# An earlier wait for the weight loads, and a new order of the small operations and weight splits ahead of the v tiles

## The chip, the cores and the metric

The kernel runs on the 8 cores of one Trainium2 chip, one sequence of 512 tokens on each, with no exchange between cores. The metric is device time in microseconds (us) of the slowest core. A core has five engines with an instruction queue each, which work in order and wait for each other by semaphores: TensorE (matmul), VectorE, ScalarE, GpSimd and SyncE (which only issues DMA transfers here).

## The reference

The model is one layer: a token tower, then attention and a feed-forward layer with weights and activations rounded to 8 bits, each with a residual and a normalisation ahead of it. Cut to what matters:

```python
x = emb_table[ids] * sqrt(128) + positional_encoding          # 512 tokens, 128 wide; transposed
xc = causal_conv3(x) + conv_b
y0 = concat(x,  softmax_over_channels(x)  @ spos0)            # per time step
y1 = concat(xc, softmax_over_channels(xc) @ spos1)
h = concat(y0, y1)                                            # (512, 512)

u = layernorm(h)
h = h + attention(u)       # its own normalisation with gamma, beta; q, k, v, causal softmax, o_proj, + u
h = h + ffn(layernorm(h))  # per-row 8-bit rounding of x and w, integer product, bias
```

## The kernel before, in words

The 512 rows of h stand in four tiles of 128 partitions: tile 0 is x, 1 its extension, 2 the convolution, 3 the extension of the convolution. Products that must be exact to 32-bit rounding are made from three terms: each operand is split into a high part (rounded by a copy) and a low part (the difference), and TensorE adds high*high, high*low and low*high.

The weights are multiplied with each other first. `qk` is the product of the q and k weights, `vo` that of the v and o weights; each is 512 by 512, loaded in four chunks of 128 rows (`raw_qk`, `raw_vo`), with both weights of a chunk side by side. For a v/o chunk c, ScalarE makes the high part of both halves (`weight_hi`, `wvo_hi_ready`), VectorE the low part of the o half (`wo_lo_part`), and GpSimd, which waits for that, the low part of the v half (`wv_lo_part`, L329). TensorE runs `vo_first(c, term)`, two matmuls each for output tiles 0 and 1, then `vo_chunk(c)` for output tiles 2 and 3, with the transposes of z (`z_t`) between the chunks, then `v_tile(0)` and so on (L769).

Beside this runs the token tower: four gathers of table rows issued by GpSimd, the sum with the positions (`tok_xs`, L988), x transposed, a softmax over the channels (exponentials on ScalarE in `tok_exp_rows`, L454; reciprocal and product on VectorE in `tok_softmax`; transposes on TensorE in `tok_sel`; the product in `tok_ext`), and the same again for the convolution, whose maximum is `tok_conv_max` (L993). Tile 1 of h comes from the first `tok_ext`, tile 3 from the second.

From each finished tile of h VectorE takes statistics (`h_statistics`, `h_means`, L1018). GpSimd turns them into constants in `ln_constants(g)`, for the group of tile 0, that of tiles 1 and 2, and that of tile 3: two small operations for z (L343, L345) and five for u (L346 to L353), each on 128 by 1 or 128 by 2 elements. VectorE needs the z constants for `normalise` (L1023); the u constants are used by GpSimd's own `residual`.

Each engine's program is a list written out by hand at the end of its block, and what stands in it runs in that order. SyncE issues the first loads at once, then waits for the third gather and issues the fourth q/k chunk, the four v/o chunks, gamma and beta. The first matmuls of TensorE are a warm-up on constants (L646).

Of the kernel before, what the change touches and what calls it, by code (L numbers as in the profile page):

```python
# [19 lines left out]
ALU = mybir.AluOpType  # L20
# [4 lines left out]
P = 128  # L25
T = 512
E = 128
NT = T // P
TAPS = 3
PAD = TAPS - 1  # L30
EPS = 1e-5
# [8 lines left out]
PT_BLOCKS = NT * (NT + 1) // 2  # L40

LN_GROUPS = (slice(0, 1), slice(1, 3), slice(3, 4))
LN_STEPS = 7
LATE = (0, 1, 2, 3)
LAST = LATE[-1]
WARM_UPS = 34
# [12 lines left out]
def program(nc, x_idx, emb, pos, conv_w, conv_b, spos, wqk, wvo, gamma, beta, ffn_w, ffn_b, out):  # L59
    with ExitStack() as ctx:  # L60
        def sb(name, shape, dt=F32):
            return ctx.enter_context(nc.sbuf_tensor(name, shape, dt))

        def sem(name):
            return ctx.enter_context(nc.semaphore(name))
# [48 lines left out]

        st_h = sb("st_h", [P, NT, 6])
        mv_h = sb("mv_h", [P, NT, 2])
        ln = sb("ln", [P, LN_STEPS, NT])
        z = sb("z", [P, NT, T])
        zt = sb("zt", [P, 2, NT, P])
        zt_hi = sb("zt_hi", [P, NT, T], F32R)  # L120
# [19 lines left out]
        q_bf = sb("q_bf", [P, NT, T], BF16)  # L140
        q_t = sb("q_t", [P, NT, T], BF16)

        vz, scale_z, ve, r1, scale_u, mr, bias_u = (ln[:, i, :] for i in range(LN_STEPS))
        hsum, sqsum, fve, fr, amax, fxs, yguard, finv = (fsm[:, i, :] for i in range(8))

        acc = [ctx.enter_context(nc.psum_tensor(f"acc{i}", [P, T], F32)) for i in range(4)]
# [35 lines left out]
        wvo_hi_ready = sem("wvo_hi_ready")  # L182
        wvo_lo_ready = sem("wvo_lo_ready")
        wo_lo_ready = sem("wo_lo_ready")
        qk_ps = sem("qk_ps")
        qk_hi_ready = sem("qk_hi_ready")
        qk_lo_ready = sem("qk_lo_ready")
# [24 lines left out]

        h_stats = sem("h_stats")
        h_moments = sem("h_moments")
        ln_step = sem("ln_step")
        z_ready = sem("z_ready")
        z_ps = sem("z_ps")
        zt_ready = sem("zt_ready")
# [38 lines left out]
        last_ready = sem("last_ready")  # L257
        passed = {nc.gpsimd: sem("pool_passed"), nc.vector: sem("dve_passed")}

        block = ctx.enter_context(nc.Block())  # L260

        def lone_wait(eng, semaphore, value):

            eng.wait_ge(semaphore, value)
            eng.sem_inc(passed[eng], 1)


        @block.sync
        def _(sp):
            def pair(dst, src, c, loaded):  # L270
                sp.dma_start(dst[:, c, :, :], src[c * P:(c + 1) * P, :, :]).then_inc(loaded[c], 16)

            sp.dma_start(raw_qk[:, 0, 0, :], wqk[0:P, 0, :]).then_inc(q0_loaded, 16)
            sp.dma_start(idx[:, :], x_idx).then_inc(idx_loaded, 16)
            sp.dma_start(raw_qk[:, 1, 0, :], wqk[P:2 * P, 0, :]).then_inc(q1_loaded, 16)
            sp.dma_start(raw_qk[:, 1, 1, :], wqk[P:2 * P, 1, :]).then_inc(qk_loaded[1], 16)
            sp.dma_start(raw_qk[:, 2, 0, :], wqk[2 * P:3 * P, 0, :]).then_inc(q2_loaded, 16)
            sp.dma_start(raw_qk[:, 2, 1, :], wqk[2 * P:3 * P, 1, :]).then_inc(qk_loaded[2], 16)
            sp.dma_start(pos_sb[:, :, :], pos.rearrange("(j p) e -> p j e", p=P)).then_inc(pos_loaded, 16)
            sp.dma_start(conv_f[:, :, :], conv_w).then_inc(conv_loaded, 16)  # L280
            sp.dma_start(conv_bias[:, :], conv_b.rearrange("(p a) -> p a", a=1)).then_inc(conv_loaded, 16)
            sp.dma_start(spos_f[:, :, :], spos).then_inc(conv_loaded, 16)
            sp.wait_ge(gathered[2], 16)
            pair(raw_qk, wqk, 3, qk_loaded)
            for c in range(NT):
                pair(raw_vo, wvo, c, vo_loaded)
            sp.dma_start(gam[:, :], gamma).then_inc(affine_loaded, 16)
            sp.dma_start(bet[:, :], beta).then_inc(affine_loaded, 16)
            sp.wait_ge(wk_lo_ready, NT)
            sp.wait_ge(wq_lo_ready, NT)  # L290
            sp.dma_start(raw_f[:, :, :], ffn_w.rearrange("(c p) n -> p c n", p=P)).then_inc(fw_loaded, 16)
            sp.dma_start(fb_bc[:, :], ffn_b.rearrange("(a n) -> a n", a=1).to_broadcast([P, T]))\
              .then_inc(fb_loaded, 16)

            for n, ready, value in ((0, out_ready, 1), (2, third_ready, 1), (1, out_ready, 2)):
                i = LATE[n]
                sp.wait_ge(ready, value)
                sp.dma_start(out[cols(i), :], f[:, i, :]).then_inc(stored, 16)
            sp.wait_ge(stored, (NT + 1) * 16)
# [3 lines left out]
        def _(pool):  # L303
# [22 lines left out]
            def wv_lo_part(c):  # L326

                pool.wait_ge(wo_lo_ready, c + 1)
                pool.tensor_tensor(wvo_lo[:, c, 0, :], raw_vo[:, c, 0, :], wvo_hi[:, c, 0, :].bitcast(F32),  # L329
                                   ALU.subtract).then_inc(wvo_lo_ready, 1)  # L330

            def ln_constants(g):

                rows = LN_GROUPS[g]
                n = g * LN_STEPS  # L340
                m, v = mv_h[:, rows, 0], mv_h[:, rows, 1]
                lone_wait(pool, h_moments, rows.stop)
                pool.tensor_scalar(vz[:, rows], v, 1.0 + EPS, EPS * EPS, ALU.mult, ALU.add).then_inc(ln_step, 1)  # L343
                pool.wait_ge(ln_step, n + 1)
                pool.tensor_tensor(scale_z[:, rows], vz[:, rows], minus_half[:, rows], ALU.pow).then_inc(ln_step, 1)  # L345
                pool.tensor_scalar(ve[:, rows], v, 1.0, EPS, ALU.mult, ALU.add).then_inc(ln_step, 1)  # L346
                pool.wait_ge(ln_step, n + 3)
                pool.tensor_tensor(r1[:, rows], ve[:, rows], minus_half[:, rows], ALU.pow).then_inc(ln_step, 1)
                pool.wait_ge(ln_step, n + 4)
                pool.tensor_scalar(scale_u[:, rows], r1[:, rows], 1.0, 1.0, ALU.mult, ALU.add).then_inc(ln_step, 1)  # L350
                pool.tensor_tensor(mr[:, rows], m, r1[:, rows], ALU.mult).then_inc(ln_step, 1)
                lone_wait(pool, ln_step, n + 6)
                pool.tensor_scalar(bias_u[:, rows], mr[:, rows], -1.0, 0.0, ALU.mult, ALU.add).then_inc(ln_step, 1)  # L353

            def residual(i):

# [46 lines left out]

            constants()
            gather()
            for c in range(NT):
                wv_lo_part(c)
            ln_constants(0)
            ln_constants(1)
            ln_constants(2)  # L410
            pool.wait_ge(ln_step, len(LN_GROUPS) * LN_STEPS)
            for i in range(NT):
                residual(i)
            ffn_weight_max()
# [18 lines left out]
        def _(act):  # L433
# [3 lines left out]
            def weight_hi(raw, hi, c, loaded, ready):  # L437
                act.wait_ge(loaded[c], 16)
                copy(hi[:, c, :, :], raw[:, c, :, :]).then_inc(ready, 1)
# [137 lines left out]
            wq_hi(3, qk_loaded[3])  # L577
            tok_sel(0)
            weight_hi(raw_vo, wvo_hi, 0, vo_loaded, wvo_hi_ready)
            weight_hi(raw_vo, wvo_hi, 1, vo_loaded, wvo_hi_ready)  # L580
            tok_exp_rows(1, tok[0][:, :].rearrange("p (j e) -> p j e", j=NT))
            tok_ext(0)
            weight_hi(raw_vo, wvo_hi, 2, vo_loaded, wvo_hi_ready)
            weight_hi(raw_vo, wvo_hi, 3, vo_loaded, wvo_hi_ready)
# [49 lines left out]
        def _(pe):  # L634
# [90 lines left out]

            def vo_first(c, term):

                pe.wait_ge(*((wvo_hi_ready, c + 1), (wo_lo_ready, c + 1), (wvo_lo_ready, c + 1))[term])
                l, r = ((wvo_hi, wvo_hi), (wvo_hi, wvo_lo), (wvo_lo, wvo_hi))[term]
                for j in range(2):  # L730
                    ins = pe.matmul(vo_bank[j][:, :], l[:, c, 0, cols(j)], r[:, c, 1, :],
                                    start=(c == 0 and term == 0), stop=(c == NT - 1 and term == 2))
                    if c == NT - 1 and term == 2:
                        ins.then_inc(vo_ps, 1)
# [148 lines left out]
            qk_last(QK_ORDER)  # L883
            vo_first(0, 0)
            vo_first(0, 1)
            vo_first(1, 0)
            vo_first(0, 2)
            vo_first(1, 1)
            tok_sel(1)
            vo_first(1, 2)  # L890
            vo_first(2, 0)
            vo_first(2, 1)
            vo_first(3, 0)
            vo_first(2, 2)
            tok_ext(1)
            vo_first(3, 1)
            vo_first(3, 2)
            vo_chunk(0)
            z_t(0)
# [40 lines left out]
        def _(dve):  # L940
# [30 lines left out]
            def wq_lo_part(c):  # L971
                dve.wait_ge(wqk_hi_ready, c + 1)
                sub(wqk_lo[:, c, 0, :], raw_qk[:, c, 0, :], wqk_hi[:, c, 0, :]).then_inc(wq_lo_ready, 1)

            def wo_lo_part(c):
                dve.wait_ge(wvo_hi_ready, c + 1)
                sub(wvo_lo[:, c, 1, :], raw_vo[:, c, 1, :], wvo_hi[:, c, 1, :]).then_inc(wo_lo_ready, 1)
# [41 lines left out]

            def normalise(i):  # L1020

                dve.wait_ge(ln_step, LN_STEPS * (0, 1, 1, 2)[i] + 2)
                dve.tensor_scalar(z[:, i, :], h[:, i, :], mv_h[:, i, 0:1], scale_z[:, i:i + 1],  # L1023
                                  ALU.subtract, ALU.mult).then_inc(z_ready, 1)

# [198 lines left out]
            h_means(1, 0)  # L1224
            wo_lo_part(1)
            tok_softmax(1)
            wo_lo_part(2)
            h_statistics(3, 1)
            tok_sel_lo(1)
            wo_lo_part(3)  # L1230
            qk_lo_part(0)
            qk_lo_part(1)
            h_means(3, 1)
            h_means(3, 2)
            normalise(0)
            qk_lo_part(2)
            h_statistics(4, 3)
# [119 lines left out]
```

## Time and profile before

| | |
|---|---|
| median of 3 runs (lowest, highest) | 92.0 us (91.19, 97.37) |
| the profiled execution | 91.01 us |
| its span, slowest core (core 0) | 89.2 us |
| spans of the 8 cores | 86.7 to 89.2 us |
| busy share of the span: TensorE, VectorE, ScalarE, GpSimd | 89%, 72%, 48%, 47% |

The span goes from a core's first instruction to its last; the time of the execution has 1.81 us more around it. The shares are means over the whole span: where engines wait is seen only in the timelines and in the chain of waits.

### The profile page before, as it was taken

Reading aid. Unit: us, or ns where it says so; the run is one execution under the profiler, and the core shown is the slowest. Engines: PE = TensorE matmul, PEld = TensorE weight load, DVE = VectorE, ACT = ScalarE, POOL = GpSimd, SP = SyncE. Lnnn points to the kernel's source line nnn. Section 1 sums busy time; section 2 is a strip of 40 time slices with the busy share of each in tenths; the row PEclk is TensorE's granted clock in tenths of the full one; section 3 lists DMA queues with packets and bytes.
Section 4 is the critical chain, followed back from the end, with each engine's and each line's share of the span. In section 5 each row is a group of like instructions: output and inputs, shape, how many; then the busy total and the mean of one; then the engine's idle time right before and its main releaser. Section 6 shows DMA issues by size and latency. Waiting matters only on the chain.

```text
span 89.2 us, 1327 instructions; the slowest of 8 cores (86.7 to 89.2 us)
## 1 busy us (share of the span) xinstructions
PE 79.7 (89%) x452; PEld 64.2 (72%) x452; DVE 64.5 (72%) x128; ACT 43.0 (48%) x95; POOL 42.2 (47%) x70
## 2 busy tenths in 40 slices
PE   5995599999999798999999999999999999998700
PEld 5973587768865485878799979889999767864400
DVE  0270879899667778998999299868657737889860
ACT  4240322974989609776082202341268548558200
POOL 5057800002535778889900520029983602677850
PEclk9999999999999999999999999999999999999995
DMA  1899935999999200000000000000000000030045
GB/s 22 285 155 178 323 125 101 220 309 242 279 233 278 110 0 4 0 0 7 7 0 0 0 0 0 0 0 7 0 0 0 0 0 0 0 118 0 0 159 194
DMA packets 4502, 7.49 MB, mean 84 GB/s; under 512 B 976, under 2 KB 2000, under 8 KB 4496
## 3 DMA queue, kind: packets, MB, share of 16 engines
q1 hardware_dynamic: 3936, 6.63, 27.5%
q10 hardware_dynamic: 432, 0.52, 1.6%
q0 software_dynamic: 128, 0.26, 0.9%
q8 instruction: 3, 0.05, 0.2%
q14 instruction: 3, 0.02, 0.1%
HBM read 6.36 MB, written 1.05 MB: 83 GB/s over the span
## 4 chain that ended last, share of the span: by engine, by line
PE 52%; DMA 18%; POOL 8%; issue 7%; ACT 6%; DVE 4%; SPq 1%; DVEq 0%; POOLq 0%
PE acc L639 13%; PE acc L769 13%; DMA raw_vo<-in_wvo 9%; PE tr L795 6%; DMA xs<-in_emb,idx 5%; DMA idx<-in_x_idx 4%; PE acc L866 3%; PE acc L746 3%; PE tok L795 3%; POOL wvo_lo L329 3%; PE acc L822 3%; PE acc L814 3%; PE acc L815 3%; ACT wvo_hi L435 2%; PE tok L758 2%
## 5 line engine op out<-in xcount | busy, mean ns | idle before, releaser
L329 POOL TENSOR_TENSOR wvo_lo<-raw_vo,wvo_hi 128x512 fp32r<-128x512 f32 x4 | 5.2, 1296 | 14.3 <-DVE wvo_lo L942 14.3
L435 ACT ACTIVATE wqk_hi<-acc 128x512 fp32r<-128x512 f32 x8 | 4.8, 598 | 12.9 <-PE acc L639 6.5
L639 PE MATMUL acc<-zt_hi,qk_hi 128*128 128x256 f32 x32 | 9.2, 286 | 0.0
L639 PE MATMUL acc<-zt_hi,qk_lo 128*128 128x256 f32 x32 | 9.0, 281 | 0.0
L639 PE MATMUL acc<-zt_lo,qk_hi 128*128 128x256 f32 x32 | 9.0, 281 | 0.0
L942 DVE TENSOR_TENSOR wqk_lo<-acc,wqk_hi 128x512 fp32r<-128x512 f32 x8 | 5.3, 679 | 3.7 <-ACT wqk_hi L435 3.7
L498 ACT ACTIVATE zt<-tok,bet,gam 128x128 f32<-128x128 f32 x16 | 6.0, 462 | 2.9 <-PE tok L758 2.9
L322 POOL DMA_INDIRECT xs<-in_emb,idx x4 | 4.9, 1216 | 4.1 <-DMA idx<-in_x_idx 3.2
L435 ACT ACTIVATE wqk_hi<-raw_qk 128x512 fp32r<-128x512 f32 x5 | 3.1, 630 | 6.7 <-DMA raw_qk<-in_wqk 6.7
L769 PE MATMUL acc<-vo_hi,zt_hi 128*128 128x512 f32 x16 | 6.4, 399 | 0.0
L715 PE MATMUL acc<-wqk_hi 128*128 128x512 f32 x16 | 4.6, 409 | 2.0 <-DVE wqk_hi L965 1.9
L769 PE MATMUL acc<-vo_hi,zt_lo 128*128 128x512 f32 x16 | 6.3, 397 | 0.0
L769 PE MATMUL acc<-vo_lo,zt_hi 128*128 128x512 f32 x16 | 6.3, 396 | 0.0
L369 POOL TENSOR_SCALAR raw_qk<-raw_qk 128x512 f32<-128x512 f32 x4 | 2.5, 619 | 7.8 <-DVE raw_qk L1198 7.8
L639 PEld LDWEIGHTS acc<-zt_lo,qk_hi 128*128 128x128 f32 x32 | 6.0, 189 | 0.0
L639 PEld LDWEIGHTS acc<-zt_hi,qk_hi 128*128 128x128 f32 x32 | 6.0, 189 | 0.0
L639 PEld LDWEIGHTS acc<-zt_hi,qk_lo 128*128 128x128 f32 x32 | 6.0, 189 | 0.0
L942 DVE TENSOR_TENSOR wqk_lo<-raw_qk,wqk_hi 128x512 fp32r<-128x512 f32 x8 | 5.3, 689 | 0.1
L389 POOL TENSOR_TENSOR raw_qk<-raw_qk,fb_bc 128x512 f32<-128x512 f32 x4 | 5.1, 1280 | 0.4 <-DVE raw_vo L1087 0.4
L435 ACT ACTIVATE wvo_hi<-raw_vo 128x1024 fp32r<-128x1024 f32 x4 | 4.3, 1065 | 1.7 <-DMA raw_vo<-in_wvo 1.7
L715 PEld LDWEIGHTS acc<-wqk_hi 128*128 128x128 f32 x16 | 2.8, 188 | 3.1 <-issue 2.3
L378 POOL TENSOR_SCALAR fsm<-fsm 128x1 f32<-128x1 f32 x4 | 1.0, 254 | 7.9 <-ACT h L534 7.6
(187 smaller groups left out, 241.0 us busy)
## 6 DMA issues: line engine op xcount, KB each, us to landing
raw_vo<-in_wvo SPq DMA_DIRECT2D x4, 512.0 KB, 8.6
raw_qk<-in_wqk SPq DMA_DIRECT2D x5, 256.0 KB, 4.5
raw_qk<-in_ffn_w SPq DMA_DIRECT2D x1, 1024.0 KB, 9.4
out<-raw_vo SPq DMA_DIRECT2D x3, 256.0 KB, 2.2
raw_qk<-in_wqk SPq DMA_DIRECT2D x1, 512.0 KB, 5.0
raw_qk<-in_wqk ACTq DMA_DIRECT2D x1, 256.0 KB, 3.6
pos_sb<-in_pos SPq DMA_DIRECT2D x1, 256.0 KB
fb_bc<-in_ffn_b SPq DMA_DIRECT2D x1, 256.0 KB, 9.6
```

Source lines behind the costliest of these rows:

```text
L322: pool.indirect_dma_start(xs[:, j, :], None, emb, bass.IndirectOffsetOnAxis(ap=idx[:, j:j + 1].bitcast(U32), axis=0)).then_inc(gathered[j] ...
L329: pool.tensor_tensor(wvo_lo[:, c, 0, :], raw_vo[:, c, 0, :], wvo_hi[:, c, 0, :].bitcast(F32), ALU.subtract).then_inc(wvo_lo_ready, 1)
L389: pool.tensor_tensor(h2b[:, i, :], h2[:, i, :], fb_bc[:, :], ALU.add).then_inc(h2b_ready, 1)
L435: return act.activation(dst, src, ACT.Copy, **kw)
L498: ins = act.activation(zt[:, i % 2, c, :], z_bank[i % 2][:, cols(c)], ACT.Identity, bias=bet[:, c:c + 1], scale=gam[:, c:c + 1])
L639: ins = pe.matmul(out_ap, l, r, start=(n == 0), stop=(n == len(terms) - 1))
L715: pe.matmul(acc[j][:, :], l[:, c, 0, cols(j)], r[:, c, 1, :], start=(c == 0 and n == 0), stop=False)
L746: ins = pe.matmul(vo_bank[j][:, :], l[:, c, 0, cols(j)], r[:, c, 1, :], start=(c == 0 and n == 0), stop=(c == NT - 1 and n == 2))
L769: ins = pe.matmul(acc[i % 2][:, :], l[:, c, cols(i)], r[:, c, :], start=(c == 0 and n == 0), stop=(c == NT - 1 and n == 2))
L795: pe.matmul(s_bank[i][:, 0:w], l[:, c, cols(i)], r[:, c, 0:w], start=(c == 0 and t == 0), stop=False)
L814: pe.matmul(o_bank[i][:, :], pt_hi[:, PT_AT[i] + k, :], v_hi[:, k, :], start=(k == 0), stop=False)
L942: return dve.tensor_tensor(dst, full, hi.bitcast(F32), ALU.subtract)
```

## The change

Four edits:

- SyncE waits for the first gather instead of the third ahead of the fourth q/k chunk and the v/o chunks.
- GpSimd's constants are cut in two functions: `ln_for_z` (two operations) and `ln_for_u` (five), each with a semaphore of its own, and put between its subtractions. The subtraction for the v half of chunk 2 goes from GpSimd to VectorE (`wv2_lo_part`).
- ScalarE runs the second exponentials ahead of the high part of v/o chunk 1 instead of behind it; TensorE runs `tok_sel(1)` after three pairs of `vo_first` instead of five, and `tok_ext(1)` one pair later.
- VectorE's list follows: the means of tiles 1 and 2 come earlier, the low part of the selection later.

```diff
@@ SyncE
-            sp.wait_ge(gathered[2], 16)
+            sp.wait_ge(gathered[0], 16)
             pair(raw_qk, wqk, 3, qk_loaded)
@@ GpSimd
+            def ln_for_z(g):
+                rows = LN_GROUPS[g]
+                lone_wait(pool, h_moments, rows.stop)
+                pool.tensor_scalar(vz[:, rows], mv_h[:, rows, 1], 1.0 + EPS, EPS * EPS, ALU.mult, ALU.add)\
+                    .then_inc(ln_z_step, 1)
+                pool.wait_ge(ln_z_step, g * Z_STEPS + 1)
+                pool.tensor_tensor(scale_z[:, rows], vz[:, rows], minus_half[:, rows], ALU.pow).then_inc(ln_z_step, 1)
...
-            for c in range(NT):
-                wv_lo_part(c)
-            ln_constants(0)
-            ln_constants(1)
-            ln_constants(2)
-            pool.wait_ge(ln_step, len(LN_GROUPS) * LN_STEPS)
+            wv_lo_part(0)
+            ln_for_z(0)
+            wv_lo_part(1)
+            ln_for_z(1)
+            ln_for_u(0)
+            ln_for_u(1)
+            wv_lo_part(3)
+            ln_for_z(2)
+            ln_for_u(2)
+            pool.wait_ge(ln_u_step, len(LN_GROUPS) * U_STEPS)
@@ ScalarE
             weight_hi(raw_vo, wvo_hi, 0, vo_loaded, wvo_hi_ready)
+            tok_exp_rows(1, tok[0][:, :].rearrange("p (j e) -> p j e", j=NT))
             weight_hi(raw_vo, wvo_hi, 1, vo_loaded, wvo_hi_ready)
-            tok_exp_rows(1, tok[0][:, :].rearrange("p (j e) -> p j e", j=NT))
             tok_ext(0)
@@ TensorE
             vo_first(0, 0)
             vo_first(0, 1)
+            vo_first(0, 2)
+            tok_sel(1)
             vo_first(1, 0)
-            vo_first(0, 2)
             vo_first(1, 1)
-            tok_sel(1)
             vo_first(1, 2)
             vo_first(2, 0)
             vo_first(2, 1)
             vo_first(3, 0)
             vo_first(2, 2)
+            vo_first(3, 1)
             tok_ext(1)
-            vo_first(3, 1)
             vo_first(3, 2)
@@ VectorE
+            def wv2_lo_part():
+                sub(wvo_lo[:, 2, 0, :], raw_vo[:, 2, 0, :], wvo_hi[:, 2, 0, :]).then_inc(wv2_lo_ready, 1)
...
             h_means(1, 0)
             wo_lo_part(1)
             tok_softmax(1)
+            h_statistics(3, 1)
             wo_lo_part(2)
-            h_statistics(3, 1)
+            wv2_lo_part()
+            h_means(3, 1)
+            h_means(3, 2)
+            wo_lo_part(3)
             tok_sel_lo(1)
-            wo_lo_part(3)
             qk_lo_part(0)
             qk_lo_part(1)
-            h_means(3, 1)
-            h_means(3, 2)
             normalise(0)
```

`ln_for_u` holds the other five operations of `ln_constants` unchanged; the first of them waits for nothing.

## Rows read from the trace of the kernel before

**Rows 1.** Chain that ended last, core 0: start us, us, what.

```profile
29.48 1.28 POOL wvo_lo L329
...
35.85 1.39 PE acc L746 x6
...
75.83 0.24 PE tok L836 x4
```

**Rows 2.** Timeline of TensorE, core 0: start us, us, what [idle before].

```profile
1.05 3.81 PE L646 MATMUL tr<-q_t 128*128 128x128 bf16 x34 [1.05 <-DVE q_t L1200]
...
9.84 1.16 PE L715 MATMUL acc<-wqk_hi 128*128 128x512 f32 x4 [1.94 <-DVE wqk_hi L965]
...
23.16 0.62 PE L731 MATMUL tr<-wvo_hi 128*128 128x512 f32 x2
...
25.70 0.66 PE L664 MATMUL tok<-ident,ex 128*128 128x128 f32 x4
...
30.81 0.74 PE L731 MATMUL tr<-wvo_hi,wvo_lo 128*128 128x512 f32 x2 [0.54 <-POOL wvo_lo L329]
...
34.13 0.63 PE L746 MATMUL acc<-wvo_hi,wvo_lo 128*128 128x512 f32 x2
35.20 0.66 PE L758 MATMUL tok<-ident,z 128*128 128x128 f32 x4 [0.44 <-DVE z L1023]
...
38.91 0.39 PE L769 MATMUL acc<-vo_hi,zt_hi 128*128 128x512 f32 x1
```

**Rows 3.** Timeline of SyncE's DMA queue, core 0.

```profile
13.52 0.33 SPq L271 DMA_DIRECT2D raw_qk<-in_wqk  x1
```

**Rows 4.** Timeline of VectorE, core 0.

```profile
12.81 1.22 DVE L988 SCALAR_TENSOR_TENSOR xs<-xs,pos_sb 128x128 f32<-128x128 f32 x4 [0.37 <-DMA xs<-in_emb,idx]
...
21.60 0.69 DVE L993 TENSOR_REDUCE nmx<-tok 128x4 f32<-128x512 f32 x1
...
24.75 0.18 DVE L998 RECIPROCAL ersum<-esum 128x4 f32<-128x4 f32 x1 [0.70 <-ACT tok L454]
...
30.51 0.24 DVE L1018 BATCH_NORM_AGGREGATE mv_h<-st_h 128x2 f32<-128x6 f32 x2
...
35.97 0.69 DVE L942 TENSOR_TENSOR zt_lo<-zt,zt_hi 128x512 fp32r<-128x512 f32 x1
36.58 1.28 DVE L942 TENSOR_TENSOR vo_lo<-tr,vo_hi 128x512 fp32r<-128x512 f32 x2
```

**Rows 5.** Timeline of ScalarE, core 0.

```profile
22.26 1.06 ACT L435 ACTIVATE wvo_hi<-raw_vo 128x1024 fp32r<-128x1024 f32 x1 [1.30 <-DMA raw_vo<-in_wvo]
23.23 0.32 ACT L454 ACTIVATE tok<-tok,nmx 128x128 f32<-128x128 f32 x1
...
24.59 0.61 ACT L435 ACTIVATE h<-tok 128x512 f32<-128x512 f32 x1
```

**Rows 6.** Timeline of GpSimd, core 0.

```profile
31.78 0.20 POOL L346 TENSOR_SCALAR ln<-mv_h 128x1 f32<-128x1 f32 x1
...
33.58 0.19 POOL L343 TENSOR_SCALAR ln<-mv_h 128x2 f32<-128x2 f32 x1
...
34.65 0.19 POOL L346 TENSOR_SCALAR ln<-mv_h 128x2 f32<-128x2 f32 x1
...
36.06 0.65 POOL L350 TENSOR_SCALAR ln<-ln 128x2 f32<-128x2 f32 x1
...
37.33 0.19 POOL L343 TENSOR_SCALAR ln<-mv_h 128x1 f32<-128x1 f32 x1
```

**Rows 7.** Timeline of VectorE, core 7.

```profile
22.78 0.68 DVE L993 TENSOR_REDUCE nmx<-tok 128x4 f32<-128x512 f32 x1
```

**Rows 8.** Stretch table, core 0: us, busy (instructions) of PE, PEld, DVE, ACT, POOL, clock, DMA.

```profile
9.00:10.00 1.00, 0.16 (x1) 0.19 (x2) 0.70 (x2) 0.00 (x0) 0.81 (x1) 1.00 0.95 315
```

**Rows 9.** Timeline of TensorE, core 4, its last line.

```profile
83.67 0.60 PE L856 MATMUL acc<-w_t,q_t 128*128 128x256 bf16 x4
```

**Rows 10.** Stretch table, core 4, columns as in rows 8.

```profile
85.00:86.00 1.00, 0.00 (x0) 0.00 (x0) 0.46 (x2) 0.00 (x0) 0.43 (x1) 0.80 0.58 219
```

More of the change, by code:

```diff
@@ L42 @@
 LN_GROUPS = (slice(0, 1), slice(1, 3), slice(3, 4))
-LN_STEPS = 7
+LN_ROWS = 7
+Z_STEPS = 2
+U_STEPS = 5
 LATE = (0, 1, 2, 3)
@@ L116, in program @@
         mv_h = sb("mv_h", [P, NT, 2])
-        ln = sb("ln", [P, LN_STEPS, NT])
+        ln = sb("ln", [P, LN_ROWS, NT])
         z = sb("z", [P, NT, T])
@@ L141, in program @@
         q_t = sb("q_t", [P, NT, T], BF16)
-        vz, scale_z, ve, r1, scale_u, mr, bias_u = (ln[:, i, :] for i in range(LN_STEPS))
+        vz, scale_z, ve, r1, scale_u, mr, bias_u = (ln[:, i, :] for i in range(LN_ROWS))
         hsum, sqsum, fve, fr, amax, fxs, yguard, finv = (fsm[:, i, :] for i in range(8))
@@ L184, in program @@
         wo_lo_ready = sem("wo_lo_ready")
+        wv2_lo_ready = sem("wv2_lo_ready")
         qk_ps = sem("qk_ps")
@@ L214, in program @@
         h_moments = sem("h_moments")
-        ln_step = sem("ln_step")
+        ln_z_step = sem("ln_z_step")
+        ln_u_step = sem("ln_u_step")
         z_ready = sem("z_ready")
@@ L258, in program @@
         passed = {nc.gpsimd: sem("pool_passed"), nc.vector: sem("dve_passed")}
+        V_LOW = ((wvo_lo_ready, 1), (wvo_lo_ready, 2), (wv2_lo_ready, 1), (wvo_lo_ready, 3))
         block = ctx.enter_context(nc.Block())
@@ L330, in wv_lo_part @@
                                    ALU.subtract).then_inc(wvo_lo_ready, 1)
-            def ln_constants(g):
+            def ln_for_z(g):
                 rows = LN_GROUPS[g]
-                n = g * LN_STEPS
-                m, v = mv_h[:, rows, 0], mv_h[:, rows, 1]
[L342 to L353, printed above, removed]
@@ new lines, in ln_for_z, with ln_for_u @@
+                lone_wait(pool, h_moments, rows.stop)
[3 more added lines that the diff above has]
+                pool.tensor_tensor(scale_z[:, rows], vz[:, rows], minus_half[:, rows], ALU.pow).then_inc(ln_z_step, 1)
+            def ln_for_u(g):
+                rows = LN_GROUPS[g]
+                n = g * U_STEPS
+                m, v = mv_h[:, rows, 0], mv_h[:, rows, 1]
+                pool.tensor_scalar(ve[:, rows], v, 1.0, EPS, ALU.mult, ALU.add).then_inc(ln_u_step, 1)
+                pool.wait_ge(ln_u_step, n + 1)
+                pool.tensor_tensor(r1[:, rows], ve[:, rows], minus_half[:, rows], ALU.pow).then_inc(ln_u_step, 1)
+                pool.wait_ge(ln_u_step, n + 2)
+                pool.tensor_scalar(scale_u[:, rows], r1[:, rows], 1.0, 1.0, ALU.mult, ALU.add).then_inc(ln_u_step, 1)
+                pool.tensor_tensor(mr[:, rows], m, r1[:, rows], ALU.mult).then_inc(ln_u_step, 1)
+                lone_wait(pool, ln_u_step, n + 4)
+                pool.tensor_scalar(bias_u[:, rows], mr[:, rows], -1.0, 0.0, ALU.mult, ALU.add).then_inc(ln_u_step, 1)
@@ L726, in vo_first @@
             def vo_first(c, term):
-                pe.wait_ge(*((wvo_hi_ready, c + 1), (wo_lo_ready, c + 1), (wvo_lo_ready, c + 1))[term])
+                pe.wait_ge(*((wvo_hi_ready, c + 1), (wo_lo_ready, c + 1), V_LOW[c])[term])
                 l, r = ((wvo_hi, wvo_hi), (wvo_hi, wvo_lo), (wvo_lo, wvo_hi))[term]
@@ L1020, in normalise @@
             def normalise(i):
-                dve.wait_ge(ln_step, LN_STEPS * (0, 1, 1, 2)[i] + 2)
+                dve.wait_ge(ln_z_step, Z_STEPS * ((0, 1, 1, 2)[i] + 1))
                 dve.tensor_scalar(z[:, i, :], h[:, i, :], mv_h[:, i, 0:1], scale_z[:, i:i + 1],
```

## The prediction, made before the result was known

> **What bounds the kernel now.** I read the chain of work that ended last first, then each engine's timeline from 20 to 40 us, then the waits. The chain goes through TensorE for about half of the span, and before 36 us it is handed about by other engines: the last piece of a weight's low part on GpSimd and the small constants for z come just ahead of TensorE's work [rows 1]. On TensorE's timeline the work from 23 us to the v tiles is a queue of pairs of matmuls at 0.46 us a pair (six in 1.39 us, [rows 1]) with two waits that matter [rows 2]: at 30.81 us the last low term of v/o chunk 3 (I call it (3,2)) waits for GpSimd's subtraction, and at 35.20 us the second transpose of z waits for VectorE's z. Without that second wait it would have begun at 34.13 + 0.46 = 34.59, so it costs 0.61 us. The first v tile begins at 38.91 and from there TensorE hardly stops; the core ends 89.2 - 38.91 = 50.29 us later. So I compute when the first v tile begins and add 50.29, and 1.81 us more for what lies around the span (91.01 - 89.2). The profiled execution is 1.0 us below the median of the runs shown, 92.0; about 2% is what a measurement of this kernel can tell from no change.
>
> **Loads that wait for the first gather.** Queued behind this wait on SyncE are the fourth q/k chunk, the four v/o chunks, gamma and beta. SyncE issued at 13.52 [rows 3]; VectorE had the first gather's rows by 12.81 after a wait for them [rows 4], so the loads start about 0.7 us earlier in this core. Of the v/o chunks, the second is the one whose arrival ScalarE waited for longest, 1.30 us at 22.26 [rows 5]. In the new order that conversion stands behind the exponentials, which begin at 22.3 (next paragraph), so the gain ends in a queue: worth 0 here. The five loads now travel beside gathers 1 to 3. No row shows that meeting; the price is between 0 and the 1.2 us by which another core's convolution maximum is later (below), and I take 0 in this core.
>
> **Second exponentials ahead of the second v/o chunk.** They need the maximum over the convolution, which VectorE ends at 21.60 + 0.69 = 22.29 [rows 4]; nothing ahead of it changes. So they start at 22.31 instead of 23.23, and the next ScalarE instruction 1.36 us later (23.23 to 24.59, [rows 5]). The conversion of chunk 1 thus starts at 23.67 and ends at 24.73 with its 1.06 us, where it had ended at 23.32. VectorE's order puts o's low part of chunk 1 ahead of the second softmax, and that low part needs this conversion. So it starts at 24.75. In a row of subtractions each adds 0.59 to 0.60 us (two take 1.28, one 0.69, [rows 4]): the softmax's reciprocal starts at 25.35. From reciprocal to selection on TensorE were 0.95 us (24.75 in [rows 4], 25.70 in [rows 2]), so the selection starts at 26.30, 0.6 later than before, although its exponentials are 0.9 earlier.
>
> **TensorE's new order.** Ahead of the selection stand only three pairs of chunk 0: 23.16 + 3 x 0.46 = 24.54. It then waits 1.76 us. From 26.30 it has the selection (0.66 us with its tail in [rows 2], of which I count 0.4), eight pairs (3.68) and the extension (three matmuls, 0.70), and comes to (3,2) at 31.1. What these need is there in time: chunk 2's low part now from VectorE at 28.0, o's chunk 3 at 28.8, the selection's low part at 29.5. Taken alone this costs 0.3 us against 30.81.
>
> **Means, and GpSimd's queue.** After the reciprocal's 0.2 and the softmax's 0.7 VectorE runs the statistics, o's low part of chunk 2 and v's low part of chunk 2 (0.60 each, from 26.2), then two means of 0.12 [rows 4]: these end at 28.2, where they had ended at 30.75. That is the gain meant for z. But GpSimd's queue is in order, and between the means and v's low part of chunk 3 now stand the z step of group 1 and the u steps of groups 0 and 1. From [rows 6]: z of group 1 took 33.58 to 34.65, 1.07 us; u of group 0 31.78 to 33.58, 1.80 us; u of group 1 34.65 to 37.33, 2.68 us. Two of these durations depend on VectorE. The 0.65 us instruction at 36.06 is of a kind that took 0.19 us at 34.65, and VectorE ran a subtraction of two SBUF operands then [rows 4]. In the new order such a subtraction (o's chunk 3, 28.2 to 28.9) runs just as z of group 1 starts: +0.46, so 1.53. While u of group 1 runs, VectorE reads PSUM or has one operand, and I take 1.9, near the 1.80 of group 0, with 1.80 and 2.68 as ends. So v's low part of chunk 3 starts at 28.2 + 1.53 + 1.80 + 1.9 = 33.4, takes 1.28 [rows 1], and (3,2) starts 0.05 behind its end as before, at 34.75 instead of 30.81. Ends: 34.2 without any hindrance, 36.5 with the long u and two more hindrances of 0.46 from the two normalisations that meet the subtraction.
>
> On that last bound: the row shows a GpSimd instruction kept waiting by VectorE. The Trainium skill (SBUF — State Buffer, "Who interferes with whom") says that of the two whichever starts first holds the shared port for the whole instruction and the other is blocked. By it the subtraction, which starts first, would not be stretched, and (3,2) would be at 34.75 at most with the short u; by the row's stretch alone up to 35.7.
>
> **Where the z wait goes.** The z constants of groups 0 and 1 are there by 29.8, so the 0.61 us at 35.20 is gone, and the next things late are none: z's transposes and v/o's high and low parts keep their distances from (3,2). The u constants, later than z's, are first needed by GpSimd itself. Moving v's low part of chunk 2 to VectorE costs 0.60 us in front of the means, counted above; it hides on no other path.
>
> **Sum, core 0.** The v tile starts at 34.75 + (38.91 - 30.81 - 0.61) = 42.24; with 50.29 the span is 92.5 and the time 94.3, +3.3. The time is that of the slowest core. In the new order the whole chain hangs on the convolution maximum, and core 7 began it 1.18 us later [rows 7]; with loads that come somewhat earlier I take 0.8 for the slowest core (0 to 1.2): 95.1.
>
> **The rivals.** *The clock falls in the new gap.* TensorE now stands still for 31.1 to 34.75, 3.6 us, after a gap of 1.8. In the span before, a gap of 1.94 us (to 9.84, [rows 2]) passed at 1.00 [rows 8]; after core 4's last matmuls, which ended at 83.67 + 0.60 = 84.27 [rows 9], the mean of 0.80 over 85 to 86 [rows 10] says that the clock fell to the lower level, 1.2 GHz, at 85.6, 1.3 us later, though there its work had been broken up already. The new gap is twice the one that was harmless. What the lower level costs is seen at the start only: 34 matmuls of 128 columns took 3.81 us, 112 ns each [rows 2], against 60 ns for such a transpose later (four in 0.24 us, [rows 1]): half speed for 3.8 us, 1.9 us lost if all of it falls on work. Some of it falls into the gap, so 0 to 1.9, I take 1.4: 96.5 us. The Trainium skill (TensorE: Matmul & The Clock Gate, "Why this matters for your kernels") warns of idle gaps between bursts of matmuls because the clock then drops to half; no gap inside this span shows it. *The clock holds:* 95.1. Speaks for it: the 1.94 us gap, and a fall already in the 1.8 us gap, whose slow stretch would lie ahead of a wait anyway and would shorten the long one. *On the other side: GpSimd's small operations fit into the gaps after all.* TensorE comes to (3,2) at 31.1; for v's low part to be there, the means must end by 24.6 (31.1 - 1.28 - 5.2). That is the point from which it decides, 3.6 us ahead of my sum; it needs the maximum to end near 18.7, while VectorE is busy without gaps ahead of it. It would give 91.01 + 0.3 - 0.61 = 90.7. *Worse:* the long u, the hindrances, and the clock: 36.5 + 7.49 + 50.29 + 1.81 = 96.1, with 0.8 and 1.9 98.8.
>
> **How the numbers follow.** Clock falls on the slowest core: 0.58, 96.5. Clock holds: 0.30, 95.1. Worse: 0.06. Fits after all: 0.06. The range from 94.0 (34.2 in place of 34.75 with nothing for the other cores is 93.8) to 98.4 leaves out the last rival and the outer end of the worst. Against 92.0, slower by over 2% begins at 93.8: 0.92; within 2% 0.05; faster 0.03.
>
> **What would show it.** Right: (3,2) waits over 3 us for GpSimd near 31 to 35 us, with the u operations directly ahead of its subtraction; the selection waits 1.5 us or more near 25; the means end near 28; no wait of z's transposes; the convolution maximum where it was; a granted clock below 1 in 32 to 39 us for the likeliest case. Wrong: the means 2 us earlier or GpSimd's steps much shorter; gathers held up by loads, with a maximum later than 23; or another wait after 42 us.

## The result, and the profile after

The changed kernel takes 97.65 us (median of four executions, 97.63 to 103.13) against 91.59 us for the kernel before (four executions, 90.64 to 97.37): a ratio of 1.0741, 95% interval 1.0599 to 1.0883. Ratios here and below are to runs of the kernel before taken beside the run in question and leave out executions in which cores ran slowed (in the one at 103.13 us four cores had a mean clock of 0.82 to 0.86) or that lie over 1.5% above the fastest, so where a median and a ratio seem to disagree the ratio counts. The prediction was 96.5 in a range from 94.0 to 98.4.

The profiled execution took 97.63 us. Its cores, with the span and the mean granted clock of TensorE; core 5 is the slowest:

```profile
core 0: 92.9 us, clock 0.981
core 1: 92.2 us, clock 0.992
...
core 5: 95.8 us, clock 0.964
```

TensorE on core 5 (start, duration, line, operation, and in brackets the idle time before it and who ended it), to be laid beside [rows 2]:

```profile
10.23 1.74 PE L725 MATMUL acc<-wqk_hi 128*128 128x512 f32 x4 [2.49 <-DVE wqk_hi L975]
...
28.34 0.66 PE L674 MATMUL tok<-ident,ex 128*128 128x128 f32 x4 [1.68 <-DVE ex L1013]
...
36.79 0.73 PE L741 MATMUL tr<-wvo_hi,wvo_lo 128*128 128x512 f32 x2 [3.45 <-POOL wvo_lo L335]
...
39.46 1.05 PE L768 MATMUL tok<-ident,z 128*128 128x128 f32 x4
...
45.81 0.40 PE L779 MATMUL acc<-vo_hi,zt_hi 128*128 128x512 f32 x1
```

The wait of 0.54 us at (3,2) has become 3.45 us, on the same instruction and for the same engine; the selection, which had not waited, waits 1.68 us; z's transposes no longer wait. From the v tile to the end are 95.8 - 45.81 = 49.99 us, against 50.29 before, so nothing later was lost.

VectorE on core 5, to be laid beside [rows 4]: the maximum over the convolution, o's low part of chunk 1, the two means, and three normalisations.

```profile
23.57 0.68 DVE L1006 TENSOR_REDUCE nmx<-tok 128x4 f32<-128x512 f32 x1
...
26.78 0.69 DVE L952 TENSOR_TENSOR wvo_lo<-raw_vo,wvo_hi 128x512 fp32r<-128x512 f32 x1 [1.84 <-ACT wvo_hi L445]
...
29.99 0.24 DVE L1031 BATCH_NORM_AGGREGATE mv_h<-st_h 128x2 f32<-128x6 f32 x2
...
32.52 0.53 DVE L1036 TENSOR_SCALAR z<-h,mv_h,ln 128x512 f32<-128x512 f32 x1
...
35.52 1.95 DVE L1036 TENSOR_SCALAR z<-h,mv_h,ln 128x512 f32<-128x512 f32 x2
```

GpSimd on core 5, to be laid beside [rows 6]: the first operation of z of group 1, of u of group 0 (and its third, L356), of u of group 1, and then the subtraction that (3,2) needs.

```profile
30.43 0.43 POOL L342 TENSOR_SCALAR ln<-mv_h 128x2 f32<-128x2 f32 x1 [1.59 <-DVE mv_h L1031]
...
31.73 0.19 POOL L352 TENSOR_SCALAR ln<-mv_h 128x1 f32<-128x1 f32 x1
...
32.64 0.47 POOL L356 TENSOR_SCALAR ln<-ln 128x1 f32<-128x1 f32 x1
...
33.72 0.19 POOL L352 TENSOR_SCALAR ln<-mv_h 128x2 f32<-128x2 f32 x1
...
35.47 1.26 POOL L335 TENSOR_TENSOR wvo_lo<-raw_vo,wvo_hi 128x512 fp32r<-128x512 f32 x1
```

From the end of the means (30.23) to the subtraction (35.47) pass 5.24 us, which GpSimd spends on small operations. TensorE needs the subtraction behind them and stands still for the last 3.45 us ahead of (3,2). That is the kernel's new bound.

The stretch table of core 5 (stretch in us, length, busy time and instructions of PE, PEld, DVE, ACT, POOL, granted clock, DMA share, GB/s) shows the clock at its lower level, 1.2 GHz, behind each of two waits of TensorE:

```profile
10.00:12.00 2.00, 1.77 (x5) 1.47 (x6) 1.97 (x5) 1.26 (x2) 0.90 (x1) 0.65 0.78 251
12.00:14.00 2.00, 2.00 (x6) 1.52 (x6) 1.70 (x7) 0.00 (x0) 0.00 (x0) 0.50 0.26 72
...
36.00:38.00 2.00, 1.21 (x5) 1.03 (x6) 1.47 (x2) 0.00 (x0) 1.75 (x4) 0.97 0.01 4
38.00:40.00 2.00, 2.00 (x7) 1.51 (x7) 0.00 (x0) 0.00 (x0) 1.53 (x6) 0.50 0.00 0
40.00:42.00 2.00, 2.00 (x9) 1.68 (x8) 0.00 (x0) 1.45 (x5) 1.98 (x3) 0.67 0.02 4
```

In the second one TensorE is busy without a gap (2.00 of 2.00) and gets half as much done: 7 matmuls in 38 to 40 us, against 13 in 42 to 44 us, back at 1.00. So the wait is paid for a second time after it has ended.

Core 1 is the comparison, for it has the same wait and no fall behind it. Its TensorE:

```profile
34.37 0.73 PE L741 MATMUL tr<-wvo_hi,wvo_lo 128*128 128x512 f32 x2 [3.45 <-POOL wvo_lo L335]
...
41.81 0.40 PE L779 MATMUL acc<-vo_hi,zt_hi 128*128 128x512 f32 x1
```

From (3,2) to the v tile are 7.44 us on core 1 and 9.02 us on core 5: the fall costs 1.58 us. Cores 3 and 4 have 9.03 and 9.00 and core 7 has 10.28. Cores 0, 2 and 6 have 7.43 or 7.44.

### The profile page after: what moved, and what is told of

It reads as the page before. It is cut to its first block, busy times and chain, and to the rows that moved or that the text cites. A ratio compares the mean times of both kernels' runs of the same rounds, so it can differ in the third digit from the quotient of the medians.

```text
span 95.8 us, 1327 instructions; the slowest of 8 cores (92.0 to 95.8 us)
## 1 busy us (share of the span) xinstructions
PE 81.6 (85%) x452; PEld 66.4 (69%) x452; DVE 66.4 (69%) x129; ACT 43.0 (45%) x95; POOL 39.8 (41%) x69
## 2 busy tenths in 40 slices
DMA packets 4502, 7.49 MB, mean 78 GB/s; under 512 B 976, under 2 KB 2000, under 8 KB 4496
## 4 chain that ended last, share of the span: by engine, by line
PE 61%; DVE 10%; DMA 8%; ACT 6%; POOL 6%; issue 4%; SPq 1%; DVEq 0%; POOLq 0%
PE acc L649 12%; PE acc L779 12%; DMA raw_qk<-in_wqk 8%; PE acc L756 7%; PE acc L725 7%; PE tr L805 5%; ACT tok L464 3%; PE acc L876 3%; PE tok L805 3%; PE acc L832 2%; PE acc L824 2%; PE acc L825 2%; PE tok L768 2%; DVE wvo_lo L952 1%; DVE ex L1013 1%
## 5 line engine op out<-in xcount | busy, mean ns | idle before, releaser
L335 POOL TENSOR_TENSOR wvo_lo<-raw_vo,wvo_hi 128x512 fp32r<-128x512 f32 x3 | 3.8, 1280 | 14.4 <-DVE wvo_lo L952 14.4
L725 PE MATMUL acc<-wqk_hi 128*128 128x512 f32 x16 | 5.2, 450 | 2.8 <-DVE wqk_hi L975 2.8
L1041 DVE CAST zt_hi<-zt 128x512 fp32r<-128x512 f32 x4 | 2.2, 542 | 4.9 <-ACT zt L508 4.9
L741 PE MATMUL tr<-wvo_hi,wvo_lo 128*128 128x512 f32 x8 | 2.6, 405 | 3.5 <-POOL wvo_lo L335 3.5
L364 POOL TENSOR_SCALAR h<-h,ln 128x512 f32<-128x512 f32 x4 | 3.0, 765 | 6.0 <-DVE z L1036 5.9
```

Source lines behind the costliest of these rows:

```text
L364: pool.tensor_scalar(u[:, i, :], h[:, i, :], scale_u[:, i:i + 1], bias_u[:, i:i + 1], ALU.mult, ALU.add)\
L725: pe.matmul(acc[j][:, :], l[:, c, 0, cols(j)], r[:, c, 1, :], start=(c == 0 and n == 0), stop=False)
```

## The experiments

Theory: GpSimd's queue is the cause. The small operations for u, which nobody needs soon, stand between the means and the subtraction that TensorE waits for, and the long wait brings a lower clock with it. Rivals: the loads beside the gathers cost the time; the exponentials ahead of the second conversion do; or the wait alone costs it and the clock nothing.

**The subtraction ahead of the u steps.** Of the changed kernel one line moves: GpSimd makes v's low part of chunk 3 ahead of both u steps.

```diff
             ln_for_z(1)
+            wv_lo_part(3)
             ln_for_u(0)
             ln_for_u(1)
-            wv_lo_part(3)
```

> The changed kernel with one move on GpSimd: v's low part of chunk 3 stands ahead of the u steps of groups 0 and 1 instead of behind them. Theory (GpSimd's queue sets the loss): the last term of chunk 3 starts about 1.53 + 1.28 us behind the means, near 31 instead of 34.4 to 36.8, TensorE's wait of 3.45 us there is gone, and with it the clock's fall in it: 91 to 93 us, the upper end if the clock falls after the 1.8 us wait for the selection. Rival (the exponentials' order and the late selection are the loss): the selection's wait is still there and the time stays at 96 or above.

Measured: 94.55 us (93.52 to 97.26) against 91.36 for the kernel before; the four executions scatter too far for a ratio. By the medians one line takes back half of the loss (97.65 - 94.55 = 3.1 us of 6.1), by the profiled execution, 93.52, two thirds. TensorE on core 0:

```profile
26.14 0.66 PE L674 MATMUL tok<-ident,ex 128*128 128x128 f32 x4 [1.69 <-DVE ex L1013]
...
30.98 0.62 PE L741 MATMUL tr<-wvo_hi,wvo_lo 128*128 128x512 f32 x2
...
38.30 0.40 PE L779 MATMUL acc<-vo_hi,zt_hi 128*128 128x512 f32 x1
```

(3,2) waits no more, on this core and on the seven others, and this core comes to the v tile 0.6 us sooner than the kernel before did (38.91, [rows 2]). The time is nevertheless above the 91 to 93 us expected. The slowest core is core 5 (span 91.7, the others 88.4 to 90.0); the selection and a stretch behind it there:

```profile
27.56 0.66 PE L674 MATMUL tok<-ident,ex 128*128 128x128 f32 x4 [2.53 <-DVE ex L1013]
```

```profile
30.00:32.00 2.00, 2.00 (x6) 1.58 (x5) 2.00 (x5) 0.81 (x2) 1.92 (x3) 0.50 0.05 14
```

So the order on GpSimd is a cause, and a second one is left: the selection's wait, with a lower clock behind it, here on core 5 alone.

**The softmax ahead of o's low part.** Of the changed kernel VectorE's order alone: the selection's inputs first.

```diff
-            wo_lo_part(1)
             tok_softmax(1)
+            wo_lo_part(1)
```

> The changed kernel with one move on VectorE: the second softmax stands ahead of o's low part of chunk 1. Theory: TensorE's 1.8 us wait for the selection goes almost wholly, the means come 0.5 us earlier, and the wait for GpSimd grows by what was won: 96.5 to 98 us. Rival (the late selection is a loss of its own that adds to GpSimd's): 95.5 to 96, 1.8 us less.

Measured: 99.5 us (97.88 to 101.08), ratio 1.0776 (1.0653 to 1.0899), no better than the change and above the 96.5 to 98 us expected. TensorE on core 2, where the selection's wait has shrunk from 1.7 to 0.71 us:

```profile
25.11 0.63 PE L674 MATMUL tok<-ident,ex 128*128 128x128 f32 x4 [0.71 <-ACT h L445]
...
34.92 1.22 PE L741 MATMUL tr<-wvo_hi,wvo_lo 128*128 128x512 f32 x2 [4.56 <-POOL wvo_lo L335]
```

TensorE is sooner at (3,2) and waits about 1.1 us longer there, 4.55 to 4.58 us on all cores. While GpSimd sets the time of (3,2), a gap closed ahead of it is only moved. The two slowest cores of this execution, 4 and 1 (spans 99.3 and 98.0, the others 94.4 to 96.4), have a cause of their own: VectorE waited 4.54 and 3.87 us there for the fourth gather (core 4's row is in the last section).

**The gaps filled with matmuls that nobody reads.** The changed kernel with four extra matmuls ahead of the second selection and thirteen ahead of (3,2), into a PSUM tile that is free then. The path through GpSimd stays; only TensorE's idleness goes.

```diff
+            pe.wait_ge(h_ready[1], 1)
+            fill_gap(4)
             tok_sel(1)
...
+            fill_gap(13)
             vo_first(3, 2)
```

> The changed kernel with 4 matmuls of 512 columns that nobody reads ahead of the selection and 13 ahead of the last term of chunk 3, 0.235 us each: TensorE is busy in both waits, and nothing else moves. Theory (the fallen clock costs 1.5 us behind the wait and up to 2.8 on one core): no granted clock below 1 from 25 to 45 us, 7.45 us on every core from the last term of chunk 3 to the first v tile, 95 to 96 us. Rival (the clock's fall is hidden, or the matmuls delay the last term): 97.5 or above.

Measured: 95.81 us (95.42 to 100.55), ratio 1.0469 (1.0371 to 1.0568). TensorE on core 1 with the filler, and the stretch table there:

```profile
30.95 3.16 PE L749 MATMUL tok<-wvo_hi 128*128 128x512 f32 x13
34.58 0.74 PE L741 MATMUL tr<-wvo_hi,wvo_lo 128*128 128x512 f32 x2 [0.47 <-POOL wvo_lo L335]
```

```profile
32.00:36.00 4.00, 3.53 (x16) 2.57 (x15) 3.12 (x5) 0.00 (x0) 3.41 (x8) 1.00 0.01 2
```

(3,2) starts as late as ever, but the clock stays at 1.00 on every core from 25 to 45 us and (3,2) to the v tile is 7.43 to 7.47 us on all of them. More work on TensorE made the kernel 1.84 us faster by the medians (97.65 - 95.81), 2.7% by the ratios: that is about what the clock costs. The 4.7% that are left are no matter of the clock; the wait at (3,2) is the largest part of them.

**The small operations alone.** The changed kernel with ScalarE's and TensorE's order of before (ScalarE's lines below). The early loads and VectorE's new list stay in it.

```diff
             weight_hi(raw_vo, wvo_hi, 0, vo_loaded, wvo_hi_ready)
-            tok_exp_rows(1, ...)
             weight_hi(raw_vo, wvo_hi, 1, vo_loaded, wvo_hi_ready)
+            tok_exp_rows(1, ...)
```

> The changed kernel with ScalarE's and TensorE's order of before: the second exponentials stand behind the high part of chunk 1 and the selection after five pairs. The new order of GpSimd and VectorE stays. Theory (GpSimd's queue is the loss): the means end near 27.6, the last term of chunk 3 starts 6.55 us behind them, near 34.2, after a wait of 4 us, and the clock falls in it on most cores: 95 to 98.5 us. Rival (the exponentials' order is the loss): 91 to 92.5 us.

Measured: 97.47 us (96.86 to 99.67), ratio 1.0604 (1.0535 to 1.0674): most of the loss. TensorE on core 5:

```profile
25.66 0.60 PE L674 MATMUL tok<-ident,ex 128*128 128x128 f32 x4
...
34.20 1.22 PE L741 MATMUL tr<-wvo_hi,wvo_lo 128*128 128x512 f32 x2 [4.36 <-POOL wvo_lo L335]
```

The selection is on time again, (3,2) waits 4.36 us, and (3,2) itself, whose pair takes 1.22 us where 0.74 is usual, starts at the lower clock. All eight cores show such a stretch here, some of them only behind the start of (3,2).

**The exponentials and the selection alone.** The kernel before with ScalarE's and TensorE's order of the change (ScalarE's lines below).

```diff
-            weight_hi(raw_vo, wvo_hi, 1, vo_loaded, wvo_hi_ready)
             tok_exp_rows(1, ...)
+            weight_hi(raw_vo, wvo_hi, 1, vo_loaded, wvo_hi_ready)
```

> The kernel before with the exponentials ahead of the high part of chunk 1 and TensorE's new order, nothing else of the change. Theory: the selection waits 1.8 us, but the last term of chunk 3 moves by only 0.3 us; 91 us where the clock holds, up to 93.5 where it falls in that wait on the slowest core. Rival (this order is the main loss): 95 or above.

Measured: 93.42 us (92.75 to 93.91), ratio 1.0147 (1.0083 to 1.021). The selection on core 1, where the clock holds (span 88.4), and on core 0, where it falls (span 91.5), with core 0's stretch table below it:

```profile
25.80 0.66 PE L664 MATMUL tok<-ident,ex 128*128 128x128 f32 x4 [1.81 <-DVE ex L1000]
...
27.48 0.66 PE L664 MATMUL tok<-ident,ex 128*128 128x128 f32 x4 [2.51 <-DVE ex L1000]
```

```profile
30.00:32.00 2.00, 2.00 (x6) 1.57 (x5) 1.78 (x5) 0.73 (x2) 1.41 (x2) 0.51 0.01 4
```

The four cores without a fall have spans of 88.4 to 89.7 us (86.7 to 89.2 before, on all eight), so there this edit costs little. The clock falls behind the selection's wait on three cores of eight (0, 4 and 6), and on core 7 earlier, from 11.5 to 15 us; their spans are 91.0 to 92.1, and the slowest core is the time.

**The loads alone, and the loads undone.** The one wait of SyncE, once put into the kernel before and once taken out of the changed kernel (there with the signs turned).

```diff
-            sp.wait_ge(gathered[2], 16)
+            sp.wait_ge(gathered[0], 16)
```

> The kernel before with the first edit alone: the loads wait for the first gather. Theory: loads 0.3 to 1.8 us earlier, ScalarE's wait for the second v/o chunk shorter, and at most 0.5 us less at the end: 91 to 92 us, not to be told from before. Rival (five loads hold up gathers 1 to 3): the convolution maximum 0.5 to 1.2 us later and 92.5 to 93 us.

> The changed kernel with the loads waiting for the third gather again. Theory: the loads are off the path in the new order, so the fast runs stay at 97 to 98 us; what may go is the fourth gather that lands 2 to 5 us behind the third on some cores, and with it the slowest cores' late maximum: up to 1 us less. Rival (the early loads are a part of the gain or loss of the change by themselves): more than 1.5 us either way.

Measured: alone 91.37 against 91.36 us, ratio 1.0009 (0.9962 to 1.0057). Undone 97.69 us (96.84 to 98.1), ratio 1.0639 (1.0564 to 1.0714), whose interval overlaps that of the whole change. So the loads do not explain the loss. They are not harmless, though. VectorE on core 7 with the loads alone waits for the fourth gather:

```profile
15.78 0.29 DVE L988 SCALAR_TENSOR_TENSOR xs<-xs,pos_sb 128x128 f32<-128x128 f32 x1 [2.82 <-DMA xs<-in_emb,idx]
```

**z ahead, u behind.** The kernel before with its constants cut in two as in the change, and nothing else of it: GpSimd makes z of each group as soon as its means can be there, and u behind all the subtractions.

```diff
-            for c in range(NT):
-                wv_lo_part(c)
-            ln_constants(0)
-            ln_constants(1)
-            ln_constants(2)
+            wv_lo_part(0)
+            ln_for_z(0)
+            wv_lo_part(1)
+            wv_lo_part(2)
+            wv_lo_part(3)
+            ln_for_z(1)
+            ln_for_u(0)
+            ln_for_u(1)
+            ln_for_z(2)
+            ln_for_u(2)
```

> The kernel before with one thing of the change: the constants are cut into z and u steps. GpSimd's list: low parts 0, z of group 0, low parts 1, 2, 3, z of group 1, then u. Theory: TensorE's wait for the second z, 0.61 us with the tail, goes, and the wait for the last low part stays: 90.7 us against 91.3 to 91.4. Rival (another wait takes its place, or the z step of group 0 delays the low parts): 91.3 or above.

Measured: 91.24 us against 91.91 us for the kernel before beside it, ratio 0.9921 (0.9878 to 0.9964). It beats the kernel before by 0.8%, with an interval that stays below 1, and the changed kernel by far. TensorE on core 0:

```profile
30.93 0.73 PE L739 MATMUL tr<-wvo_hi,wvo_lo 128*128 128x512 f32 x2 [0.55 <-POOL wvo_lo L332]
...
34.70 0.60 PE L766 MATMUL tok<-ident,z 128*128 128x128 f32 x4
...
38.36 0.40 PE L777 MATMUL acc<-vo_hi,zt_hi 128*128 128x512 f32 x1
```

(3,2) waits 0.55 us as before, z's second transpose waits no more, and the v tile starts 7.43 us behind (3,2) instead of 8.10 (38.91 - 30.81, [rows 2]). The idea of the change, z early, is good by the 0.6 us that the z wait cost; most of what it lost it lost by what came along on GpSimd ahead of the subtraction.

**All reordered, loads as before.** The changed kernel with the softmax first, SyncE's old wait, and on GpSimd only the u step of group 0 ahead of the subtraction (GpSimd's lines below).

```diff
-            ln_for_z(1)
             ln_for_u(0)
-            ln_for_u(1)
             wv_lo_part(3)
+            ln_for_z(1)
+            ln_for_u(1)
```

> The changed kernel mended in three places: the loads wait for the third gather again, the second softmax stands ahead of o's low part of chunk 1, and GpSimd's list is low parts 0, z of group 0, low parts 1, u of group 0, low parts 3, z of group 1, then the rest. Theory: u of group 0 fits between two low parts, the last term of chunk 3 starts near 30.2, its wait and that for the second z are gone, the selection waits 0.7 us: 90 to 90.8 us against 91.4 to 91.9. Rival (the selection's wait still lets the clock fall on some core, or the low part of chunk 1 is late): 92 or above.

Measured: ratio 0.9995 (0.9924 to 1.0067), where a gain of about 1% was hoped for; the profiled execution took 90.93 us, just above the 90 to 90.8 expected. TensorE on core 3:

```profile
26.27 0.63 PE L674 MATMUL tok<-ident,ex 128*128 128x128 f32 x4 [0.73 <-ACT h L445]
...
31.53 0.74 PE L741 MATMUL tr<-wvo_hi,wvo_lo 128*128 128x512 f32 x2
```

The long gap is gone, the selection still waits 0.73 us here, and no core's clock falls between 20 and 45 us: the whole 7% is back. Apart from the softmax this kernel keeps VectorE's new list, with v's low part of chunk 2, so that list is no large part of the loss. That the kernel isn't better than before may be the u step's doing, in part; no run tried it alone. Beside VectorE's subtractions it took 2.34 us (27.84 to 30.18) on this core, where the prediction's 1.80 for it came from [rows 6].

**z ahead, with the early loads.** The kernel of the experiment before last with SyncE waiting for the first gather.

> The kernel before with z and u cut apart (the run that gained 0.8%) and the loads waiting for the first gather. Theory: what early loads give by the last high part of chunk 3 (up to 0.5 us) and what they take by the late fourth gather cancel, as in the loads alone: within 0.4 us of the run without them, 0.9% under before. Rival: now that the wait for z is gone the loads are on the path, and it is 0.5 us better still.

Measured: ratio 1.0108 (1.0021 to 1.0194), about 2% behind the 0.9921 of the same kernel with the old wait, and neither of the two expectations. Seven cores of the profiled execution have spans of 86.1 to 88.5 us, but core 0 has 89.5. Its VectorE:

```profile
16.67 0.29 DVE L996 SCALAR_TENSOR_TENSOR xs<-xs,pos_sb 128x128 f32<-128x128 f32 x1 [3.13 <-DMA xs<-in_emb,idx]
```

Its v tile starts at 39.32 us, those of the others by 38.52. With the z wait gone, a late fourth gather on one core set the time of this execution.

Beside the kernel before, then: the loads alone 0.1%, the exponentials alone 1.5%, the small operations with the early loads 6.0%, all of it 7.4%.

## Why the prediction was nearly right, and which terms missed

**The mechanism held, with its size.** The prediction put (3,2) 6.55 us behind the means and TensorE's wait at 3.6 us. Measured on core 5 are 36.79 - 30.23 = 6.56 us and 3.45 us; core 1 has 34.37 - 27.82 = 6.55. That it is GpSimd's order is shown by moving it (one line ended the wait at (3,2) on all eight cores and took back 3.1 of 6.1 us) and by the small operations without the new order of ScalarE and TensorE, which cost 6.0%.

**Inside that sum the terms missed a little and cancelled.** Small operations from z of group 1 to u of group 1 were to take 1.53 + 1.80 + 1.90 = 5.23 us; they took 1.30 + 1.99 + 1.75 = 5.04 (30.43 to 35.47): z and u of group 1 were put too long, u of group 0 too short. The 0.20 us from the means' end to GpSimd's start was not in the sum and fills the difference; that the total came out to 0.01 us is luck. In its sum the prediction counted hindrance only where VectorE subtracts two operands from SBUF. But u of group 0 met the normalisation at 32.52, which reads one tile, and its third operation took 0.47 us where its like takes 0.19. The Trainium skill (SBUF — State Buffer, "Who interferes with whom") counts the copy, the cast and the tensor-scalar form among the VectorE operations that can take the port pair shared with GpSimd; this row agrees, 0.47 against 0.19.

**The outer bound of the subtraction was not reached.** The two normalisations that meet it could, by the stretch of a row, have made it longer by 0.92 us. It took 1.26 us, no more than its like on this core (1.29 at 23.74 and 27.55), and the normalisations, which started 0.05 us behind it, paid instead: 1.95 us for two (35.52), where one had taken 0.53. The rule of the Trainium skill (SBUF — State Buffer, "Who interferes with whom"), by which whichever starts first keeps the other out, is the one that this trace bears out. It was named in the prediction and used for the smaller bound.

**The selection.** From the start of the maximum to the selection 4.70 us were worked out and 28.34 - 23.57 = 4.77 measured, with a wait of 1.68 us where 1.76 was predicted. What missed is the price of it, "0.3 us taken alone": alone it costs 1.5%, 1.4 us of 91.91, since the clock falls behind that wait on some cores. The prediction put a price only on a fall behind the second gap; its remark that a fall behind the first would lie ahead of a wait and shorten it is right for the changed kernel. Core 0 shows it, TensorE's timeline first and then a stretch:

```profile
26.76 0.66 PE L674 MATMUL tok<-ident,ex 128*128 128x128 f32 x4 [1.90 <-DVE ex L1013]
...
35.22 0.73 PE L741 MATMUL tr<-wvo_hi,wvo_lo 128*128 128x512 f32 x2 [1.83 <-POOL wvo_lo L335]
```

```profile
28.00:30.00 2.00, 2.00 (x6) 1.61 (x5) 2.00 (x6) 2.00 (x5) 1.07 (x2) 0.50 0.99 109
```

The clock was low at 28 to 30 us, the wait at (3,2) shrank to 1.83 us, and no fall followed it. With the long wait gone, as in the first experiment, the same fall is paid in full.

**The clock's fall was the likeliest case and came.** 1.4 us were taken for it; core 5 against core 1 gives 1.58, the filled gaps 1.84 in the median. Core 7, low from 33.9 to 40.7 us, lost 10.28 - 7.44 = 2.84, more than the 1.9 that the prediction allowed. That bound came from the 3.8 us in which the warm-up's matmuls took twice as long. They are no reading of the clock, for the stretch table of [rows 8] has 1.00 for core 0 from 1 to 5 us too, and no run shows what slowed them. On core 7 the lower level lasted 6.8 us. The rival in which the clock holds was put at 95.1 us; the kernel with the gaps filled shows it at 95.81.

**The step that was mis-sized is the one for the slowest core.** 0.8 us were taken, with 1.2 as the end. Seven cores start the maximum at 21.16 to 22.11 us, so "unchanged" held for them; core 5 starts it at 23.57, 1.97 us later than the 21.60 of [rows 4]. Its TensorE waited 2.49 us for the second q/k chunk and went on at 10.23, 0.39 us later than in [rows 2]; the clock then was at 0.65 and 0.50 in the two stretches from 10 to 14 us, where the 1.94 us wait of [rows 2] had passed at 1.00, and that leaves 1.58 us for the fall. Nothing that the change moved runs before 12.78 us, where SyncE issues the fourth q/k chunk on this core (13.52 in [rows 3]), so this is a loss that the execution happened to have, not one of the change. Kernels with the loads as before have such an early fall on one core too: core 7 of the exponentials alone (0.50 from 12 to 15 us) and core 1 of z ahead (0.50 from 11.5 to 14.5). The 0.8 was argued from core 7's late maximum before and from the loads; core 7 began at 21.37 this time, and the loads were not it. The other two executions near 97.65 us end on cores 6 and 7 with nearly the same span, 95.8 and 95.9; what made those the slowest no trace shows. Put into the sum: 94.3 for core 0, + 1.97, + 1.53 for the clock (9.02 against the 7.49 of the sum), - 0.30 for the shorter tail is 97.5, against 97.63.

**The loads at nothing** is right for the time (1.0009 alone), and the 0.7 us that they start earlier did end in ScalarE's queue (on core 0 the conversion of chunk 1 starts behind the exponentials at 24.10 without a wait). The bound of 1.2 us for their meeting with the gathers was too small for a single core in other kernels: waits for the fourth gather of 2.82 and 3.13 us are shown above.

**The z wait** went, as predicted, and its 0.61 us is the gain that is kept where u stands behind.

## What to carry to other kernels

On an engine that works in order, ask of every moved step not what it needs but what stands behind it: five cheap operations per group, each a few tenths of a us, put ahead of the one subtraction that TensorE waits for cost about five times the 0.61 us wait that the new order was to remove (3.1 us came back when the subtraction went ahead of them). Cut off what is needed soon (two operations for z) and leave the rest behind the work that others wait for. A wait of TensorE is to be priced twice, by its length and by the clock behind it, on the slowest of eight cores; and a gap closed ahead of a later wait gained nothing here while that wait stood.

## What was not expected of the hardware

- The clock fell to 0.50 behind waits of 1.90 and 2.49 us (changed kernel, cores 0 and 5), 2.51 us (exponentials alone, core 0) and 2.53 us (subtraction ahead, core 5), while waits of 2.52 us (exponentials alone, core 2) and of 3.45 us (changed kernel, core 1) passed at 1.00. So the length of a wait alone did not decide it. The Trainium skill (TensorE: Matmul & The Clock Gate, "Why this matters for your kernels") warns of idle gaps between bursts of matmuls; the trace agrees that they cost, 1.58 us on core 5. Which core it hits differs from execution to execution: the lowest mean clock of the changed kernel, 0.964, was on cores 5 and 7 in the profiled one, on 6 and 7 in another and on 0 in a third.
- With the loads issued behind the first gather, VectorE waited 1.7 us or more for the fourth gather on some core in six of the seven profiled executions, though not in that of the changed kernel itself. The longest such wait was on core 4 of the second experiment, VectorE's sums of the third and the fourth gather:

```profile
13.27 0.29 DVE L1001 SCALAR_TENSOR_TENSOR xs<-xs,pos_sb 128x128 f32<-128x128 f32 x1 [0.54 <-DMA xs<-in_emb,idx]
...
18.11 0.29 DVE L1001 SCALAR_TENSOR_TENSOR xs<-xs,pos_sb 128x128 f32<-128x128 f32 x1 [4.54 <-DMA xs<-in_emb,idx]
```

  With the old wait the longest such wait was 1.57 us, and that sum had started by 14.51 us on all cores of the five profiled executions. Whether the loads hold up the gather's descriptors or its data was not tried.
